# Token front pass and weight quantisation moved into the main block of an adaLN, Koopman-attention and FP4 feed-forward kernel

## The edit

The separate front block is gone; its steps run in the main block, with the same arithmetic, in buffers that the main pass does not yet use. Batches 0 to 3 come first, 4 to 7 are woven with the first gram stage, 8 to 15 with the Schur products of group 0, behind lead(0). Group 0's transposed tokens and moments stay in SBUF. The first projection of the subspace (`head`) is a step of its own, for the next group behind `output`. The quantised weights stay in SBUF, in a buffer of their own; one piece is quantised ahead of each schur(g), the last included, and one ahead of each orthogonalise(g) but the last. Loops of VectorE, GpSimd and SyncE over groups are written out.

```diff
@@ -183,267 +183,6 @@
 
-def front_pass(nc, x, ln_g, ln_b, c, wmod, s_mod, s_c, s_xnt, s_base):
...
@@ -556,7 +295,7 @@
             self.eng.wait_ge(self.emptied, self.base + mark)
 
 
-def main_pass(nc, Wq, Wk, Wv, Wo, w_gate, w_up, w_down, s_mod, s_c, s_xnt, s_base, s_x1, s_wgu, s_wdn, out):
+def main_pass(nc, x, ln_g, ln_b, c, wmod, Wq, Wk, Wv, Wo, w_gate, w_up, w_down, s_mod, s_c, s_xnt, s_base, s_x1, out):
...
         NW = len(FI_CHUNKS)
-        w_rows, w_tmp = xb[:].rearrange("p t d -> p (t d)"), xc[:].rearrange("p t d -> p (t d)")
+        w_rows, w_tmp = sb("w_rows", [P, 2 * NW * D + FI]), outer_all
...
+        S = 4
+        slots = region(pair[:], *[tokens] * (4 * S))
+        x_s, h_s, n_s, base_s = (slots[S * i:S * i + S] for i in range(4))
+        xt_s, c_s = (region(buf[:], *[tokens] * S) for buf in (xb, xc))
+        md_s = [v for buf in (basis[:].rearrange("p r s d -> p (r s d)"), yb[:]) for v in region(buf, (3, D), (3, D))]
+        raw_s, mv_s, rstd_s, nm_s = [], [], [], []
+        lng, lnb, *rest = region(xa[:, HP:], (D,), (D,), *((S, NC, 6), (S, NC, 2), (S * NC,), (S * NC,)) * 2)
...
+            def front(self, b):
+
+                self.pe.wait_ge(xn_ok, b + 1)
+                bank = self.u.fill()
+                for t in range(NC):
+                    last = nc.tensor.transpose(bank[:, t * P:(t + 1) * P], n_s[b % S][:, t], ident[:])
+                self.done(last)
+                bank = self.u.fill()
+                for t in range(NC):
+                    last = nc.tensor.matmul(bank[:, t * P:(t + 1) * P], n_s[b % S][:, t], n_s[b % S][:, t], start=True, stop=True)
+                self.done(last)
+                if b == GB_N - 1:
+                    self.at["first"] = self.u.mark()
+                yield
...
@@ -704,19 +497,22 @@
 
                 def load_and_scale(tp):
                     bb = tp // 2
-                    if tp % 2 == 0:
-                        self.pe.wait_ge(cg_in[bb % 2], (g * 2 + (bb // 2 + 1)) * 16)
+                    if g == 0:
+                        self.u.need(self.at["first"])
+                    elif tp % 2 == 0:
+                        self.pe.wait_ge(cg_in[bb % 2], ((g - 1) * 2 + (bb // 2 + 1)) * 16)
                     for i in range(2):
+                        moment = cg[bb % 2][:, 2 * (tp % 2) + i] if g else cc[:, 2 * tp + i]
                         for half in range(2):
                             bank = self.u.fill()
-                            last = nc.tensor.matmul(bank[:], cg[bb % 2][:, 2 * (tp % 2) + i], wk[:, 8 * half:8 * half + 8, :].rearrange("p h d -> p (h d)"),
+                            last = nc.tensor.matmul(bank[:], moment, wk[:, 8 * half:8 * half + 8, :].rearrange("p h d -> p (h d)"),
                                                     start=True, stop=True)
                             self.done(last)
                     self.at["ck", tp] = self.u.mark()
 
                 def project(tp):
                     self.u.need(self.at["ck", tp])
-                    if tp % 2 == 1:
+                    if g and tp % 2 == 1:
                         self.pe.sem_inc(cg_used, 1)
                     for half in range(2):
                         bank = self.u.fill()
...
@@ -751,15 +547,16 @@
 
             def turn_rows(self):
 
-                self.pe.wait_ge(rows_in, 16 * (2 * NW + 2))
...
+            def head(self, g):
+
+                if g:
+                    self.pe.wait_ge(cc_in, g * 16 * GB_N)
+                m = yield from self.moments(lambda t: wv[:, :, 0:R], None)
+                self.at["head"] = yield from self.down_to_heads(wk, xb, m)
+
             def subspace(self, g):
 
-                self.pe.wait_ge(cc_in, (g + 1) * 16 * GB_N)
-                m = yield from self.moments(lambda t: wv[:, :, 0:R], None)
-                m = yield from self.down_to_heads(wk, xa, m)
-                m = yield from self.apply_inverse(m, xb[:])
+                m = yield from self.apply_inverse(self.at["head"], xb[:])
...
+            def normalise(self, b, k):
+                if b >= B:
+                    return
+                s_ = b % S
+                self.act.wait_ge(nm_ok[k], b + 1)
+                src, dst = ((x_s, h_s), (h_s, n_s))[k]
+                for t in range(NC):
+                    last = nc.scalar.activation(dst[s_][:, t], src[s_][:, t], ACT.Identity, bias=nm_s[k][:, s_, t:t + 1], scale=rstd_s[k][:, s_, t:t + 1])
+                last.then_inc(hat_ok[k], 1)
+
+            def front_open(self):
+                for b in range(2):
+                    self.normalise(b, 0)
+                self.normalise(0, 1)
+
+            def front(self, b):
+                self.normalise(b + 2, 0)
+                self.normalise(b + 1, 1)
+                if b >= 2 * GB_N:
+                    self.act.wait_ge(kept_out[b % S], stored(b))
+                turned_, moment = (xnt[b][:], cc[:, NC * b:NC * b + NC]) if b < GB_N else (xt_s[b % S], c_s[b % S])
+                bank = self.u.empty()
+                self.move(turned_, bank[:].rearrange("p (t d) -> p t d", d=D))
+                bank = self.u.empty()
+                self.move(moment, bank[:].rearrange("p (t d) -> p t d", d=D))
+                self.flag(evac_ok)
+                yield
...
             straight(ffn(e, *steps[end:]))
 
         def run(eng, e):
+            e.modulation()
+            e.front_open()
+            straight(fronts(e, 0, 2))
             e.weights()
-            straight(feed(e, 0))
-            e.lead_return(0)
-            e.schur(0)
+            straight(fronts(e, 2, GB_N))
+            first = feed(e, 0)
+            next(first)
+            next(first)
+            woven(e, (first, FEED_UNITS - 8), (fronts(e, GB_N, 2 * GB_N), 2 * GB_N))
+            straight(e.lead_return(0))
+            woven(e, (e.schur(0), SCHUR_UNITS), (fronts(e, 2 * GB_N, B), 4 * GB_N))
             straight(feed(e, 1))
+            straight(e.head(0))
             for g in range(G - 1):
                 if g == 0:
                     straight(e.assemble(g))
                 else:
                     woven(e, (e.write(g - 1), WRITE_UNITS), (e.assemble(g), ASSEMBLE_UNITS))
                 straight(e.subspace(g))
-                e.lead_return(g + 1)
-                e.schur(g + 1)
+                straight(e.lead_return(g + 1))
+                straight(e.schur(g + 1))
                 if g + 2 < G:
-                    woven(e, (e.output(g), OUTPUT_UNITS), (feed(e, g + 2), FEED_UNITS))
+                    woven(e, (chain(e.output(g), e.head(g + 1)), OUTPUT_UNITS + HEAD_UNITS), (feed(e, g + 2), FEED_UNITS))
                 else:
                     e.grams_read()
                     straight(e.output(g))
+                    straight(e.head(g + 1))
             last_group(e, G - 1)
 
 
...
+                front(0)
+                sp.dma_start(wk[:], Wk.rearrange("k (h d) -> k h d", h=H)).then_inc(weights_in, 16)
+                sp.dma_start(wv[:], Wv.rearrange("k (h d) -> k h d", h=H)).then_inc(weights_in, 16)
+                sp.dma_start(xa[:, 0:HP, :], Wq.rearrange("k (h d) -> k h d", h=HP)).then_inc(weights_in, 16)
+                sp.dma_start(wo[:], Wo.rearrange("(h p) n -> p h n", p=P)).then_inc(weights_in, 16)
+                for b in range(1, GB_N):
+                    front(b)
                 for w, (buf, at, n) in zip((w_gate,) * NW + (w_up,) * NW, ffn_w):
                     sp.dma_start(buf[0:n], w[at:at + n, :]).then_inc(ffn_w_in, 16)
                 sp.dma_start(ffn_wd, w_down).then_inc(ffn_w_in, 16)
-                load_c(0, range(2, GB_N))
-                load_c(1, range(2))
-                load_cc(0)
-                sp.wait_ge(ffn_w_ok, 1)
-                for i, (buf, at, n) in enumerate(ffn_w):
-                    sp.dma_start(s_wgu[i // NW, at:at + n, :], buf[0:n]).then_inc(ffn_w_saved, 16)
-                sp.dma_start(s_wdn, ffn_wd).then_inc(ffn_w_saved, 16)
-
-                load_c(1, range(2, GB_N))
-                with sp.Fori(0, G - 2) as g:
+                for b in range(GB_N, B):
+                    front(b)
+                store_front(B - 1)
+                for i in range(S):
+                    sp.wait_ge(kept_out[i], stored(B + i))
+
+                load_c(1, range(GB_N))
...
-                for i, (buf, at, n) in enumerate(ffn_w):
-                    sp.dma_start(w_in[0:n, i], s_wgu[i // NW, at:at + n, :]).then_inc(rows_in, 16)
-                sp.dma_start(w_in_down, s_wdn).then_inc(rows_in, 16)
...
+                for b in range(2):
+                    rsqrt(b, 0)
+                rsqrt(0, 1)
+                make_identity(nc, pool, decay[:], ident_ok, 2, DECAY)
+                for b in range(2 * GB_N):
+                    front(b)
                 roots(1)
+                for b in range(2 * GB_N, B):
+                    front(b)
                 roots(2)
...
+                def front(b):
+                    h, base, n = h_s[b % S], base_s[b % S], n_s[b % S]
```

(153 more changed lines are left out.)

302 lines of the change are left out of this document (61 added, 241 removed).

## What the kernel has to compute

```python
# x: 16 batches x 512 tokens x 128 (4 chunks of 128 tokens); c: 16 x 128; wmod: 128 x 768
mod = (_silu(c) @ wmod).reshape(16, 6, 1, -1)
sa, ca, ga, sb, cb, gb = (mod[:, i] for i in range(6))
ga, gb = (2 * (g >= 0) - 1) * jnp.maximum(jnp.abs(g), 0.25)        # for g in (ga, gb)
h = _layernorm(x) * (1 + ca) + sa
x = x + ga * attention(h)
h = _layernorm(x) * (1 + cb) + sb
x = x + gb * ffn(h)

# attention(h): xn = _layernorm(h) * ln_g + ln_b; q, k, v = xn @ Wq, Wk, Wv; 16 heads of 64
# for each head and chunk:
G = Kc.T @ Kc + RIDGE_EPS * I
W = jnp.linalg.solve(G, Kc.T @ Vc)
U = I[:, :8]
for _ in range(2):
    U, _ = jnp.linalg.qr(W @ U)
S_new = 0.9 * S + U @ (U.T @ W)
out = 0.125 * (Qc @ S_new)
# attention returns h + out @ Wo
# ffn: gate, up (128 -> 352), silu(gate) * up, down (352 -> 128); each operand, weights too,
# goes through a blockwise FP4 quantisation (blocks of 16) first
```

## Baseline

| | |
|---|---|
| median of 3 runs | 1456.5 us (1454.24 to 1461.4) |
| profiled execution | 1457.91 us, span 1456.1 us |
| TensorE (PE) busy | 976.6 us, 67% |
| VectorE (DVE) busy | 1170.8 us, 80% |
| ScalarE (ACT) busy | 649.3 us, 45% |
| GpSimd (POOL) busy | 230.1 us, 16% |
| mean granted TensorE clock | 0.844 of full speed |
| chain that ended last | PE 38%, DVE 29%, issue 12%, ACT 6% |

### Profiler output for the unedited kernel

How to read it: one execution, slowest core, us unless ns; L and a number is a source line. 1 busy time by engine, 2 the same in 40 slices (tenths; PEclk the granted TensorE clock), 3 DMA queues, 4 the chain that set the end, 5 groups by cost and what they waited for, 6 DMA issues and landing times.

```text
span 1456.1 us, 43177 instructions
## 1 busy us (share of the span) xinstructions
PE 976.6 (67%) x17599; PEld 757.7 (52%) x17599; DVE 1170.8 (80%) x3577; ACT 649.3 (45%) x1311; POOL 230.1 (16%) x149
## 2 busy tenths in 40 slices
PE   1333850289178789797799788770746938699388
PEld 0332530265167667776667777570644725566154
DVE  5886739949999759998769997799882778867896
ACT  3654540146135466544366554450333623465154
POOL 3552001101102001112201113102141001003000
PEclk9855885599669899999899899995787978799699
DMA  2554210000100000100201001111012020111001
GB/s 79 162 178 170 78 45 0 1 18 23 36 4 3 4 3 17 40 4 19 87 10 38 12 4 36 57 58 68 3 51 92 17 59 16 33 44 30 15 22 30
DMA packets 49812, 60.54 MB, mean 42 GB/s; under 512 B 3808, under 2 KB 30144, under 8 KB 49616
## 3 DMA queue, kind: packets, MB, share of 16 engines
q1 hardware_dynamic: 49616, 57.80, 12.6%
HBM read 37.27 MB, written 20.51 MB: 40 GB/s over the span
## 4 chain that ended last, share of the span: by engine, by line
PE 38%; DVE 29%; issue 12%; ACT 6%; POOL 2%; DMA 1%; SPq 0%; DVEq 0%; POOLq 0%; ACTq 0%
PE a_bank L871 5%; PE a_bank L785 4%; PE a_bank L877 3%; PE a_bank L861 3%; DVE a_total L1617 3%; DVE a_outer L1615 3%; DVE a_blocks L1620 3%; PE a_bank L992 3%; PE a_bank L977 2%; DVE a_outer L1611 2%; PE a_bank L929 2%; PE a_bank L712 2%; DVE a_blocks L1622 2%; DVE a_recip L1597 2%; PE a_bank L839 2%
## 5 line engine op out<-in xcount | busy, mean ns | idle before, releaser
L1130 ACT ACTIVATE a_work<-a_bank 128x512 f32<-128x512 f32 (+1 forms) x193 | 110.8, 600 | 207.8 <-PE a_bank L839 172.0
L1521 POOL TENSOR_TENSOR a_root<-a_recip,a_half 128x32 f32<-128x32 f32 (+2 forms) x24 | 89.9, 3744 | 666.0 <-DVEq L1606 647.2
L839 PE MATMUL a_bank<-a_ident,a_blocks 128*128 128x128 f32 x256 | 41.9, 338 | 163.7 <-DVE a_blocks L1631 163.7
L1611 DVE TENSOR_TENSOR a_outer<-a_blocks,a_weight 128x62 f32<-128x62 f32 (+15 forms) x248 | 129.5, 522 | 0.0
L1617 DVE TENSOR_REDUCE a_total<-a_outer 128x62 f32<-128x62 f32 (+30 forms) x248 | 127.1, 512 | 0.3
L839 PEld LDWEIGHTS a_bank<-a_ident,a_blocks 128*128 128x128 f32 x256 | 40.0, 208 | 164.8 <-DVE a_blocks L1631 164.8
L1615 DVE TENSOR_TENSOR a_outer<-a_blocks 128x60 f32<-128x60 f32 (+14 forms) x240 | 119.2, 497 | 0.7 <-DVE a_outer L1611 0.7
L1620 DVE TENSOR_TENSOR a_blocks<-a_blocks,a_outer 128x60 f32<-128x60 f32 (+14 forms) x240 | 118.4, 493 | 0.0
L712 PE MATMUL a_bank<-a_wk,a_cg 128*128 128x512 f32 x256 | 117.3, 602 | 0.0
L1130 ACT ACTIVATE a_solve<-a_bank 128x512 f32<-128x512 f32 (+2 forms) x184 | 87.0, 522 | 64.8 <-PE a_bank L877 49.4
L1130 ACT ACTIVATE a_scaled<-a_bank 128x512 f32<-128x512 f32 (+1 forms) x130 | 65.6, 530 | 92.7 <-PE a_bank L861 55.7
(11 more groups left out here) (201 smaller groups left out, 2364.7 us busy)
## 6 DMA issues: line engine op xcount, KB each, us to landing
f_x<-in_L_attn_x SPq DMA_DIRECT2D x16, 256.0 KB, 3.2
s_xnt<-f_xt SPq DMA_DIRECT2D x16, 256.0 KB, 2.1
s_c<-f_cm SPq DMA_DIRECT2D x16, 256.0 KB, 2.3
s_base<-f_base SPq DMA_DIRECT2D x16, 256.0 KB, 2.8
a_cg<-s_c SPq DMA_DIRECT2D x16, 256.0 KB, 2.8
a_cc<-s_c SPq DMA_DIRECT2D x16, 256.0 KB, 3.5
a_xnt<-s_xnt SPq DMA_DIRECT2D x16, 256.0 KB, 3.7
a_base_in<-s_base SPq DMA_DIRECT2D x13, 256.0 KB, 2.6
```

The lines of the kernel that those rows point to most:

```text
L839: last = nc.tensor.transpose(bank[:, i * P:(i + 1) * P], rows_[:, :, 4 * rb + i], ident[:])
L1130: nc.scalar.activation(out, view, ACT.Copy, scale=scale).then_inc(emptied, 1)
L1521: nc.gpsimd.tensor_tensor(root[:, :, a:b], recip[:, :, a:b], half[:, :, a:b], ALU.pow).then_inc(roots_ok, 1)
L1611: known = ch.inc(V.tensor_tensor(terms, m[:, :, i:HB, 0:i], bcast(weight[:, :, 0:i], 2, n_i), ALU.mult))
```

## Timing with the edit

Run time went down by 5.8%.

The changed kernel takes 1376.1 us (median of 4 runs, 1371.4 to 1377.7) against 1459.0 us before (4 runs, 1454.2 to 1468.8): ratio 0.942, 95% interval 0.936 to 0.947, 83 us less. The profiled execution took 1375.56 us, with a span of 1373.8 us.

A forecast was written before the change was run, and what follows sets the result against it. Stages run one after another until the first Schur factorisation; in the loop the path runs through TensorE's assemble and subspace. Sum: 1456.5 - 93 + 20 - 8 - 8 = 1367.5, so 1368 us, range 1342 to 1392.

The forecast's parts named there:

- 73 ahead of the first Schur factorisation: Front part up to the first Schur factorisation: 93 us saved, 20 given back, net 73 us.
- 16 behind it: After the first Schur factorisation: 8 us from the loop's three turns and 8 from the last group.
- the starting point: Time of the kernel before, from which the forecast subtracted its gains: 1456.5 us.
- The first factorisation was forecast for 111 us: Front part: first factorisation starts at about 111 us, not at 204, which saves 93 us.
- four batches and the weight transposes to 53 us: Start of the kernel: four batches end near 48 us at 7 us each; weight transposes add 5.
- the gram stage's 50 us plus 8 for four batches more: First gram stage: its 50 us plus some 8 us of TensorE and ScalarE work for four more batches.
- The gap behind it was forecast at 62 us: First factorisation's end to first Schur factorisation: eight batches and one weight piece, 62 us where 42 stood, 20 given back.
- the weight piece: Ahead of the first Schur factorisation: one quantisation piece follows the batches, 24.5 / 4, about 6 us.
- the batches: they were sized 7 us each: Behind the first factorisation: eight batches at 7 us each outlast the Schur products, whose TensorE work fills 34 of 42 us.
- its way to be slower: Weave of batches with Schur products: ScalarE's one order stalls VectorE and TensorE on each other; 1470 us, slower 0.02.
- In the loop 8 us were forecast: Three turns together: head (8.4 us) leaves TensorE's path, pieces fit beside it and into waits; 8 us less.
- In the last group 8 us were forecast: Last group: head off the path, and weight reloads ahead of transposes that waited 29 us gone; 8 us less.

## Afterwards

### Why the prediction was right, and where its sizes were off

Forecast were 1368 us, range 1342 to 1392; measured were 1376.1. Direction, main mechanism and range held. The forecast gain was 89 us, the measured one 83: 64 instead of 73 ahead of the first Schur factorisation, 18 instead of 16 behind it. The remaining 2.5 us are the starting point, 1456.5 us in the forecast and 1459.0 in the comparison.

**The main cause.** Most of the gain is 64 us ahead of the first Schur factorisation, which starts at 259.6 instead of 323.8 us. It has two parts. The larger is overlap: with all sixteen batches run ahead of the gram stage, in the same single block, the kernel took 1414.5 us, so the two weaves are worth 38 us. Of that, the weave with the Schur products is worth 20.5 (1396.6 us with it alone undone), and the one with the gram stage, by subtraction, 18; that split is uncertain by some 4 us, for the clock named below. The second part is that the two blocks have become one: with both weaves undone the first Schur factorisation still came 23 us earlier than before. In the kernel before, TensorE waited 14.8 us at the block boundary for the attention weights, then transposed them for 4.8 us, and its batches followed each other every 7.2 us, against 6.6 in one block. The forecast counted the boundary without naming it, since it let the gram stage follow the batches and the transposes at once.

**The first factorisation was forecast for 111 us and came at 115.3.** The terms were right: four batches and the weight transposes to 53 us (the gram products began at 55.2), then the gram stage's 50 us plus 8 for four batches more. The miss is mostly TensorE's granted clock, for which the sum had no term: the old gram stage had run at 1.00 throughout. In the changed kernel it was 0.78 between 54 and 66 us, where the first sixteen gram products took 9.1 us, and 0.87 between 103 and 116 us, where the last 32 products took 5.5. In the kernel with only the weave of batches and Schur products undone, whose instructions are the same up to there, it was 1.00 and 0.98, the same products took 7.1 and 3.9 us, and the first factorisation started at 111.15 us.

**The gap behind it was forecast at 62 us and was 66.6 (42.4 before).** This is the step that failed, in the sizes of two terms. First the weight piece: 24.5 us of VectorE's busy time divided by four pieces gave 6 us, but the piece takes 7.2. Busy time leaves out the time between instructions that wait for each other, and the window held somewhat less than four pieces. Start to start it could have been read off the trace of before: 160.23 to 167.41 us.

```profile
160.23 0.29 DVE L493 TENSOR_REDUCE a_xc<-a_xb 128x8 f32<-128x128 f32 x1
167.41 0.28 DVE L493 TENSOR_REDUCE a_xc<-a_xb 96x8 f32<-96x128 f32 x1
```

Second the batches: they were sized 7 us each from the old front pass, 56 in all. Alone behind the first factorisation they take 6.0 us each on average, 48 in all, but woven with the Schur products 59.5. The forecast named this coupling only as its way to be slower, at a total of 1470 us that it did not work out, and left it at nothing in the sum. That 56 came near 59.5 is luck: a batch sized too long and a coupling sized at nothing nearly cancelled.

The coupling is a ring of waits over three engines that each keep to one order: in these 66.6 us VectorE waits for ScalarE's normalisation 12.0 us (1.1 with the batches alone), ScalarE for TensorE's products 7.2, TensorE for VectorE's tokens 12.4. One round of it in the changed kernel:

```profile
209.88 2.06 ACT L936 ACTIVATE a_solve<-a_bank 128x512 f32<-128x512 f32 x4 [3.01 <-PE a_bank L674]
211.81 3.18 ACT L961 ACTIVATE a_pair<-a_pair,a_xa 128x128 f32<-128x128 f32 x8
...
213.57 0.69 DVE L1602 TENSOR_TENSOR a_pair<-a_pair,a_yb 128x512 f32<-128x512 f32 x1 [3.61 <-ACT a_pair L961]
```

The input of the normalisation (L961) was there at 206.8 us, from VectorE. It ran at 211.8, behind ScalarE's 3.0 us of waiting for the products and the emptying of their banks, and VectorE waited 3.6 us for it. Perfetto Trace Analysis of the Trainium skill, section Sequencer Loop, says that an engine's instruction goes into its engine's queue and waits there for semaphore readiness; the trace agrees, in that this normalisation stood 5.0 us behind waiting work of the other strand.

That the order decides, and not slower instructions, is shown twice. VectorE's 163 instructions of the eight batches are busy 44.5 us alone and 45.2 woven. And with the batches placed earlier in the order, with the same work, the ring's waits all grew, the batches took 64 us, and the kernel 1389.6 us.

**In the loop 8 us were forecast, 9.8 measured.** The step was that the first projection of the subspace, the head (8.4 us), leaves TensorE's path, that the weight pieces ahead of the orthogonalisations take its place on VectorE, and that those ahead of the Schur factorisations fit into waits. Both halves were tested. With the seven pieces left out (the feed-forward weights then stay unquantised), 58 us of VectorE's time, the kernel gained 10.3 us only: most of them lie beside TensorE's work. With the head put back it lost 16.5 us, about 6 of them in the loop and 9 in the last group. The three turns gained 5.8, 5.1 and -1.2 us. That the third gained nothing goes with its pieces: without them it took 201.5 us instead of 209.8. The last one, 10.9 us long, made the fourth Schur factorisation start 4.9 us behind the arrival of its blocks; where the rest of the 8.3 us arose was not isolated.

**In the last group 8 us were forecast, 8.4 measured.** The forecast gave them to two causes, the head and the weight reloads; the head alone is behind them. From the fourth Schur factorisation to the end the kernel before took 507.1 us, the changed one 498.7, and the changed one with the head put back 507.5, though its reloads are gone too. The reloads could not give more, since the transposes of the weight rows wait in the same place for the row of gates (`a_gb_in`), which SyncE issues behind the last stores of the group before. In the changed kernel:

```profile
1022.74 0.43 SPq L1375 DMA_DIRECT2D a_gb_in<-s_mod  x1
...
1027.51 1.41 PE L555 MATMUL a_bank<-a_ident,a_w_rows 128*128 128x128 f32 x6 [26.74 <-issue]
```

26.7 us of waiting, where it had been 28.9; the row of before had already named `a_gb_in`, and not the weights, as what ended the wait.

**What lies ahead.** Both engines now set the loop's pace. VectorE holds 66% of the chain, but 58 us taken from it gave 10.3 us back, because TensorE's chain is only a few microseconds shorter per turn: the last three Schur factorisations start 1.5, 3.5 and 4.9 us behind the arrival of their blocks.

### What to carry to other kernels

A stage's own duration is not what it costs when it is woven into another: on three engines that each run in a fixed order, every hand-over of one strand also holds up the other. Price the strand alone (48 us here), then together (59.5), and try the weave's ratio rather than trust that earlier is better: with the batches weighted 24 units instead of 16 in their weave, which places them earlier, the kernel took 13.5 us more. A later place was not tried. An engine without a single wait on the path may still have work on it that is nearly free, when the next engine is a few microseconds behind; the place where the next wait would appear tells how much. For a chain of small dependent instructions take the price from start to start, not from busy time. And before a few microseconds of a TensorE stage are put down to a change, compare the granted clock of that stage.

### What the runs showed of the hardware

Two short VectorE instructions of the weight pieces, of the same kind, took 0.17 us for 128x8 elements and 0.23 us for 128x128: sixteen times the elements for a third more time. VectorE: DVE Perf Modes of the Trainium skill, section The TRN2 errata, says that such operations carry a fixed cost for each instruction, so that small ones suffer most; the two numbers agree. A piece of 26 such instructions, none larger than 128x128, was busy 6.3 us and took 7.2 from start to start.

The granted TensorE clock of the first 40 us differed between kernels that issue the same instructions there. Windows of the changed kernel, then of the one with the head put back:

```profile
17.00:40.00 23.00, 5.23 (x24) 4.94 (x25) 17.43 (x69) 9.79 (x23) 10.09 (x14) 0.50 0.58 187
```

```profile
17.00:40.00 23.00, 4.90 (x22) 4.61 (x23) 17.11 (x69) 9.70 (x23) 9.77 (x14) 1.00 0.55 185
```

It stood at 0.50 (1.2 GHz) in one and 1.00 (2.4 GHz) in the other, in a stretch where TensorE was busy 5 of 23 us, and the first factorisation started at 115.3 and 116.7 us: the clock of that stretch decided nothing.

In the gram stage behind it, where TensorE is nearly full, it did decide. Windows of the changed kernel, then of the one whose weave of batches and Schur products alone was undone, again with the same instructions:

```profile
54.00:66.00 12.00, 11.31 (x51) 5.69 (x49) 5.25 (x23) 6.02 (x11) 4.34 (x5) 0.78 0.33 97
```

```profile
54.00:66.00 12.00, 11.38 (x63) 6.63 (x64) 4.72 (x23) 8.30 (x18) 3.76 (x5) 1.00 0.30 88
```

The first sixteen gram products took 9.1 us at 0.78 and 7.1 at 1.00. The last 32 products of the stage, which in both kernels come after 2.7 us without work, took 5.5 us in one and 3.9 in the other. With a start 0.6 us earlier this makes up the 4.1 us between the two first factorisations, 115.28 and 111.15 us. In the other profiled kernels with the same instructions there the clock between 54 and 66 us was 0.71 to 0.75, and the first factorisation started at 115.9 to 116.7 us.
